# A bidirectional Mamba layer with a mixture of experts: one more wait for GpSimd and another split of the drives

**Profile.** One profiled execution on the slowest core, in us unless ns is written; L12 is line 12 of the kernel. 1 busy time (PEld: TensorE's weight loads), 2 busy tenths in 40 slices (PEclk: granted clock), 3 DMA queues, 4 the chain that ended last, 5 costly groups with the idle time before them and its releaser, 6 DMA issues. The chain is left out here.

```text
span 4241.0 us, 51953 instructions
## 1 busy us (share of the span) xinstructions
PE 3444.8 (81%) x16640; PEld 2235.1 (53%) x16864; DVE 3820.7 (90%) x3339; ACT 2690.8 (63%) x4674; POOL 3238.1 (76%) x1477
## 2 busy tenths in 40 slices
PE   7878788878787888787878888867687667999998
PEld 3455455555555555555555555555455545555554
DVE  1899999999999999999999999999999985676776
ACT  4777778777877787778777777777677651111110
POOL 0899999999999999999999999999999980000000
PEclk9899999999999999999999998989898888999999
DMA  4566666666666666666666666655566654112110
GB/s 143 188 217 210 215 219 230 217 227 207 218 208 216 219 227 216 227 206 217 206 217 216 227 216 222 206 206 199 204 208 210 201 181 153 60 65 83 59 65 15
DMA packets 342819, 789.81 MB, mean 186 GB/s; under 512 B 32008, under 2 KB 157456, under 8 KB 338480
## 3 DMA queue, kind: packets, MB, share of 16 engines
q1 hardware_dynamic: 342576, 786.80, 55.4%
HBM read 709.10 MB, written 77.59 MB: 185 GB/s over the span
## 5 line engine op out<-in xcount | busy, mean ns | idle before, releaser
L1132 POOL TENSOR_TENSOR c_sb<-state,c_sb 128x1024 f32<-128x1024 f32 x1024 | 2445.6, 2409 | 189.5 <-DVE state L1049 186.9
L597 PEld LDWEIGHTS y_ps<-ident,c_sb 128*128 128x128 f32 x8192 | 1030.4, 152 | 469.7 <-issue 296.3
L857 ACT ACTIVATE decay<-delta,neg_a 128x1024 f32<-128x1024 f32 x896 | 1019.6, 1140 | 368.9 <-DVE state L1049 366.0
L597 PE MATMUL y_ps<-ident,c_sb 128*128 128x128 f32 x8192 | 1164.3, 291 | 55.0 <-POOL c_sb L1132 54.3
L1049 DVE TENSOR_TENSOR_SCAN state<-decay,carry,u_ps 128x1024 f32<-128x1024 f32 x448 | 1044.7, 2343 | 12.3
L1049 DVE TENSOR_TENSOR_SCAN state<-decay,u_ps 128x1024 f32<-128x1024 f32 x448 | 1018.1, 2283 | 12.2
L1027 DVE TENSOR_TENSOR u_ps<-dx,u_ps 128x1024 f32<-128x1024 f32 x688 | 831.9, 1209 | 27.5 <-PE u_ps L559 27.5
L559 PE MATMUL u_ps<-parts,row_sel 128*128 128x512 bf16 x1153 | 414.5, 429 | 368.1 <-DVE state L1049 318.8
L1324 POOL TENSOR_SCALAR rs<-mv 128x4 f32<-128x4 f32 x32 | 7.3, 228 | 694.8 <-DVE mv L1497 694.8
L847 ACT ACTIVATE dxs<-dxT,bT 128x128 f32<-128x128 f32 x1664 | 506.2, 388 | 0.0
L1395 PE MATMUL pE<-w_exp,x1T 128*128 128x512 f32 x1024 | 460.4, 598 | 27.8 <-DVE v L1581 27.8
(11 more groups left out here) (133 smaller groups left out, 3984.1 us busy)
## 6 DMA issues: line engine op xcount, KB each, us to landing
c_sb<-bc_rows SPq DMA_DIRECT2D x1024, 512.0 KB, 6.1
decay<-bc_rows SPq DMA_DIRECT2D x128, 512.0 KB, 3.9
win<-xi_all SPq DMA_DIRECT2D x24, 1030.0 KB, 8.1
xi_all<-io SPq DMA_DIRECT2D x64, 256.0 KB, 2.9
y_half<-ys SPq DMA_DIRECT2D x64, 256.0 KB, 7.5
y_fwd<-y_half SPq DMA_DIRECT2D x64, 256.0 KB, 6.1
y_all<-ys SPq DMA_DIRECT2D x64, 256.0 KB, 7.5
y<-y_all SPq DMA_DIRECT2D x16, 1024.0 KB, 5.4
```

The source lines that it names most:

```text
L597: last = nc.tensor.matmul(y_ps[:, k * P:(k + 1) * P], c_sb[:, r % CRING, k * P:(k + 1) * P], ident[:, :], is_transpose=True, start=(n == 0 ...
L857: nc.scalar.activation(decay[:, s % DECAYS, :], delta[:, g % 2, :], ACT.Exp, scale=neg_a[:, unit_of(u)[2], m, n:n + 1]).then_inc(decay_rea ...
L1132: nc.gpsimd.tensor_tensor(out=c_sb[:, s % CRING, :], in0=state[:, s % RING, :], in1=c_sb[:, s % CRING, :], op=ALU.mult).then_inc(hc_ready, 1)
```

**Old kernel.**

| | before |
| --- | --- |
| median of 3 runs | 4244.46 us |
| the profiled execution, its own time | 4242.81 us |
| its span in the profile | 4241.0 us |
| busy: TensorE, VectorE, ScalarE, GpSimd | 81%, 90%, 63%, 76% of the span |
| GpSimd's product L1132: busy, mean | 2445.6 us, 2409 ns, 1024 times |
| GpSimd's product L1132: shortest, median, longest | 2331, 2365, 3392 ns |
| idle before L1132, for the scan | 186.9 us, 159 times |
| softplus minimum L1018: shortest, median, longest | 1199, 1350, 4466 ns, 64 times |
| who waited for L1132 | TensorE y_ps, 54.3 us, 77 times; its weight loads 164.4 us |
| VectorE's waits from 400 to 3300 us | 12.5 us for TensorE's u_ps, 7.1 us for GpSimd's decay |

**Task.**

```python
def _mamba_dir(xi, z, conv_w, conv_b, xproj_w, dtproj_w, dtproj_b, A_log, Dp):
    xc = jax.nn.silu(_causal_dwconv(xi, conv_w, conv_b))
    x_dbl = jnp.einsum('bld,ed->ble', xc, xproj_w)
    dt = x_dbl[..., :DT_RANK]
    Bm = x_dbl[..., DT_RANK:DT_RANK + D_STATE]
    Cm = x_dbl[..., DT_RANK + D_STATE:]
    delta = jax.nn.softplus(jnp.einsum('blr,dr->bld', dt, dtproj_w) + dtproj_b)
    A = -jnp.exp(A_log)

    def step(h, inp):
        xt, dlt, bt, ct = inp
        h = jnp.exp(dlt[:, :, None] * A) * h + (dlt * xt)[:, :, None] * bt[:, None, :]
        return (h, jnp.einsum('bdn,bn->bd', h, ct))
    ...
    y = ys.transpose(1, 0, 2) + Dp * xc
    return y * jax.nn.silu(z)
...
x = _layernorm(x + _L0_attn_ref(x, ...), axis=-1)
x = _layernorm(x + _L0_ffn_ref(x, ...), axis=-1)
return x
```

**Patch.** ScalarE makes 14 drives in each unit in place of 13: its steps 59, 61, 63 at the end of the unit become 58, 60, 61, 63, so VectorE makes 42 in place of 43. In the step in which VectorE takes the softplus minimum behind its scan, GpSimd's product of this step waits for that minimum also.

```diff
-ACT_STEPS = (9, 11, 13, 15, 25, 27, 29, 41, 43, 46, 59, 61, 63)
+ACT_STEPS = (9, 11, 13, 15, 25, 27, 29, 41, 43, 46, 58, 60, 61, 63)
...
                 def weigh(u, j, s):
 
+                    g = s // NS
                     pool.wait_ge(scan_done, s + 1)
                     pool.wait_ge(c_loaded[s % CRING], 16 * (s // CRING + 1))
+                    if j % NS == START[j // NS] + 7 and g + 1 < GROUPS:
+                        pool.wait_ge(soft_ready, g + 2)
                     nc.gpsimd.tensor_tensor(out=c_sb[:, s % CRING, :], in0=state[:, s % RING, :], in1=c_sb[:, s % CRING, :], op=ALU.mult).then_inc(hc_ready, 1)
```

**Predicted.** The prediction took VectorE to bound the step loop. From 4244 us it took off 39 us for the softplus minimum and 18 us for the drives and added 7 us for GpSimd's lag: 4194 us, range 4178 to 4222.

**Effect.** Change in run time: -0.46%.

| | before | after |
| --- | --- | --- |
| median | 4246.49 us (5 runs, 4242.57 to 4250.64) | 4227.23 us (5 runs, 4226.76 to 4227.62) |
| the profiled execution, its own time | 4242.81 us | 4226.80 us |
| its span | 4241.0 us | 4225.0 us |
| start of the last product of GpSimd | 3488.4 us | 3437.9 us |
| from there to the end of the span | 752.6 us | 787.1 us |

The ratio of after to before is 0.9954, with a 95% interval from 0.9941 to 0.9968: 0.46% faster. The rows on GpSimd's last product show that this is the rest of two much larger numbers. The steps became 50.5 us shorter, and the experts' part (here the time from the start of that product to the end of the span), of which the change touches no line, became 34.5 us longer. The two profiled executions differ by 16.0 us in their spans, the medians by 19.3 us.

A forecast was written before the change was run, and what follows sets the result against it.

The forecast's parts named there:

- the gain of one operation: VectorE's softplus minimum in the step loop, 64 times: mean from 2061 to about 1450 ns, a gain of 39 us.
- what GpSimd would take back: In the step loop, GpSimd's growing lag makes TensorE and VectorE wait more often: 7 us given back.
- VectorE bounds the steps: Step loop, 400 to 3400 us: VectorE waited only 12.5 us for TensorE and 7.1 us for GpSimd.
- The softplus minimum (L1018) stands still behind a product of GpSimd: Step loop: VectorE stands still for one whole GpSimd product, about 2.35 us; holding that product back gains 39 us.
- One drive (the multiplication that makes a step's input) less per unit: VectorE, each of 16 units: 1209 ns less the overlap of some 0.05 us, a gain of 18 us.
- ScalarE and TensorE take the 14th drive with nearly no wait: Per unit, 2.4 us of ScalarE scaling and 1.1 us of transposes, expected to bring nearly no wait.
- GpSimd's later start gives 7 us back: GpSimd starts four products per unit about 1.2 us later; TensorE and VectorE wait more, 7 us lost.
- The way to a slower kernel, GpSimd with too little room: Step loop: 64 holds of 1.2 us (77 us) reach VectorE against 57 us gained, giving 4264 us; chance of slower 0.04.

**Why the prediction was right or wrong.**

The prediction said 4194 us (4178 to 4222); 4227.23 us was measured, outside the range. The direction was right. **The step that failed was never written as a term: the sum took the experts' part as untouched, since no line of it changed.** It became 34.5 us longer (from the start of GpSimd's last product to the end 787.1 us in place of 752.6). That is the whole miss: the changed kernel with 16 idle semaphore increments added to VectorE's program, ahead of this part, took 4191.20 us. That this is within 3 us of the forecast is partly luck: the gain of one operation was set 4 us too high and what GpSimd would take back 3 us too high, and the two nearly cancel.

The main cause of the measured outcome is a gain of 50.5 us in the steps, of which 34.5 us are lost again in the experts' part, most of them at VectorE's jumps back in its loop. Taking 16 drives (multiplications, one in each of the 16 units) out of VectorE's program moved this loop 16 instructions forward in the program. From its new place, VectorE stood still twice after each of the 5 jumps back, each time waiting for nothing that the profile shows, 17.1 us in all (9.3 + 7.8), and the instruction queue moved 35 packets in the experts' part in place of 10. Three runs show that this follows the number of VectorE's instructions ahead of the loop, and neither GpSimd's new wait, nor the other engines' programs, nor the earlier end of the steps. GpSimd's wait alone, with VectorE's program at its old length, took 4205.21 us with an experts' part of 750.7 us. The whole change with 16 idle instructions added took 4191.20 us and 750.0 us. The kernel before with 240 idle instructions added and no part of the change took 4275.15 us, 0.75% slower than without them, and 780.3 us. That the standing still is the loading of instructions is read from the packets: at each of the 5 jumps back two of them fall beside the two waits. In the kernel with 16 idle instructions, none falls near the jump back that was looked at.

The Trainium skill, "Runtime: NRT & Kernel Launch", section "Instruction fetch mechanics", describes this: instructions are loaded in blocks of 256, most engines hold two blocks, and "a taken branch whose target isn't in the current 2-page window forces a DMA fetch of the target page before execution can continue". By an estimate from the Trainium skill's block length, a loop of VectorE's length here (349 instructions in the compiled program) fits into two blocks from some places and needs three from others, and a shift by -16 and one by +240 are the same. The runs agree: -16 and +240 gave 5 times two waits of about 1.9 and 1.5 us, 0 and -16 + 16 gave none. Where exactly the block ends wasn't measured, and no shift was run that by this rule should leave the loop unharmed; that the second wait comes only two operations after the first fits a boundary right behind the head of the loop.

Two short waits cost more than they last. In the experts' part TensorE waited 46.7 us for VectorE ahead of its expert matmuls in place of 27.8, and these matmuls were busy for 474.7 us in place of 460.4: 18.9 and 14.3 us, together 33.2 of the 34.5 us. One jump shows how. VectorE's own two waits are 3.4 us. From the start of the result's four operations to TensorE's four matmuls behind the gap it took 3640.22 - 3631.27 = 8.95 us in the changed kernel and 3634.54 - 3628.93 = 5.61 us in the one with the 16 idle instructions, 3.3 us more. Up to the transposes that follow, it was 21.1 against 14.7 us, so another 3.0 us or so had been lost by then: TensorE had idled 5.06 us in place of 1.71, and its granted clock was 0.50 (1.2 GHz) in the next window of 5 us, in which four matmuls took 3.78 us in place of 1.98.

The other steps, one by one:

- *VectorE bounds the steps, so what it loses shortens the kernel.* Right for the steps: the busy time that its softplus minimum and its drives lost, 54.3 us (129.5 to 94.6 us and 831.9 to 812.5 us), came out there as 50.5 us.
- *The softplus minimum (L1018) stands still behind a product of GpSimd (its multiplication of a scanned state with C) that overtakes it; holding this product back brings its mean from 2061 to 1450 ns, 39 us.* Right in its mechanism, slightly too large: 1486 ns in the same window, and 34.9 us over all 64. The 2061 ns are the mean of the 57 from 400 to 3400 us; over all 64 it was 2024 and became 1477. Before, 15 of the 64 took 3.77 us or more, after the change none. Its longest fell from 4466 to 2169 ns, and products of GpSimd of up to 3392 ns, stretched by the minimum, are gone (longest 2415 ns). The Trainium skill, "SBUF — State Buffer", section "Who interferes with whom", says that a VectorE instruction with two SBUF inputs contends with a GpSimd instruction that reads SBUF; the minimum has two SBUF inputs, and the traces agree: 3.84 us beside GpSimd's products against 1.20. The Trainium skill, "SBUF — State Buffer", section "Summary: rules for kernel authors", says that of such a pair the second to issue is fully blocked until the first finishes. The trace agrees only in part: the minimum that began at 2048.45 us waited for the product that was running, and then for the next product also, although it had begun about 0.4 us ahead of that one; where the two differ the measurement decides.
- *One drive (the multiplication that makes a step's input) less per unit is worth 18 us.* Right: 19.4 us of VectorE's busy time. Alone, with no wait for GpSimd, the new split made the steps 30.3 us shorter and the kernel no faster (4242.35 us), since its shorter program brings the loop's penalty by itself. That it shortened the steps by more than the drives came from the minimum (129.5 to 118.6 us, 11 long ones in place of 15).
- *ScalarE and TensorE take the 14th drive with nearly no wait.* Right: VectorE waited 5.9 us in 13 places for the drives that TensorE turns back for ScalarE, and before for none.
- *GpSimd's later start gives 7 us back, through TensorE's longer waits and VectorE's.* The sum went the way that was feared, and the size was a little large: 54.3 less 50.5 is 3.8 us. The way it would come wasn't borne out: VectorE's wait for TensorE's spread B stayed at 27.5 us, and TensorE's for GpSimd's products fell from 54.3 to 53.9 us. GpSimd waits 85.8 us for the minimum, but its idle time for the scan shrank by 88.9 us: the wait was taken out of slack.
- *The way to a slower kernel, GpSimd with too little room,* didn't come about. A way through the place of the experts' loop wasn't named.

**What to carry to other kernels.**

An edit that changes the number of instructions of an engine also moves every loop that stands behind it in the same engine's program. So compare the traces part by part, the untouched parts too; where an untouched loop has become longer and its first operations wait for nothing that is shown, once for each jump back, and the instruction queue has moved more packets there, add some idle instructions (here 16, as many as the edit had taken out) to that engine ahead of the loop, at a place where it waits anyway, and time again. In a kernel where VectorE is the limit, an operation of it with two SBUF inputs should not start while GpSimd has reading work ready: a wait of 1.4 us on GpSimd's side, out of its slack, took 34.9 us off 64 such operations of VectorE here.

**What the runs showed of the hardware that wasn't expected.**

- A jump back of VectorE to the head of a loop of 349 instructions cost nothing or two waits of about 1.9 and 1.5 us, by the number of its instructions ahead of the loop: 16 fewer brought the waits, 16 idle ones put in their place took the waits away, 240 more in the kernel before brought them also. The experts' part moved 35 instruction packets with the waits and 10 without.
- Behind 5.06 us of idle time TensorE's granted clock read 0.50 for most of the next 6 us; at the same place with 1.71 us of idle time it read 1.00 throughout. So 17.1 us of VectorE's waits went with 34.5 us of the kernel's time, 14.3 of them in matmuls that took longer.
- An operation of VectorE that had already begun was overtaken by GpSimd's next product: 15 of the 64 softplus minima took 3.77 to 4.47 us in place of 1.20, each begun while GpSimd was in the first of two products that ran back to back.
- The place of the loop hid the worth of an edit: the half of the change that looked worthless when timed alone (the new drives, ratio 1.0001) was worth 14 us (4205.21 against 4191.20) once the loop stood well.
